# Two-layer graph network: message tiles without padding, running sums by node modulo 128 through DRAM

**Profile.** How to read it: one execution, slowest core, us unless ns; L and a number is a source line. 1 busy time by engine, 2 the same in 40 slices (tenths; PEclk the granted TensorE clock), 3 DMA queues, 4 the chain that set the end, 5 groups by cost and what they waited for, 6 DMA issues and landing times. The chain is left out here.

```text
span 9899.7 us, 121453 instructions
## 1 busy us (share of the span) xinstructions
PE 7319.0 (74%) x23227; PEld 4478.4 (45%) x23227; DVE 5752.4 (58%) x17420; ACT 3518.7 (36%) x7703; POOL 5264.5 (53%) x5387
## 2 busy tenths in 40 slices
PE   0526666666666999999998566666666658999985
PEld 0413333333333555555556333333333346666664
DVE  7966666666665433333434677777777783333335
ACT  0313343333332333333334334443433353333324
POOL 0137777777771000000243677777777746777753
PEclk9858787878777999999999777777777758999997
DMA  3234444444444000000124444444444542222229
GB/s 101 75 79 110 110 111 110 110 110 110 110 110 65 19 19 17 15 19 17 22 23 85 126 113 111 112 111 112 112 111 112 103 120 64 71 64 70 66 60 316
DMA packets 570415, 866.54 MB, mean 88 GB/s; under 512 B 203579, under 2 KB 418742, under 8 KB 569482
## 3 DMA queue, kind: packets, MB, share of 16 engines
q0 software_dynamic: 240688, 582.71, 24.9%
q1 hardware_dynamic: 302680, 254.34, 8.3%
q10 hardware_dynamic: 26626, 25.65, 0.7%
HBM read 710.67 MB, written 164.36 MB: 88 GB/s over the span
## 5 line engine op out<-in xcount | busy, mean ns | idle before, releaser
L1210 POOL DMA_INDIRECT k_arena<-htab,g1sm_src x1856 | 1826.4, 984 | 618.8 <-issue 511.3
L1314 PE MATMUL g1sm_sump<-k_arena,g1sm_to 128*128 128x264 f32 x3712 | 1589.9, 560 | 754.5 <-DVE g_acc L1473 727.2
L1210 POOL DMA_INDIRECT k_arena<-htab,g0sm_src x1856 | 1826.1, 984 | 604.3 <-issue 517.7
L1314 PE MATMUL g0sm_sump<-k_arena,g0sm_to 128*128 128x260 f32 x3712 | 1449.5, 525 | 577.8 <-DVE g_acc L1473 557.5
L1459 DVE TENSOR_TENSOR k_arena<-k_arena 128x256 f32<-128x256 f32 x3712 | 1531.6, 413 | 437.2 <-issue 290.4
L1314 PEld LDWEIGHTS g1sm_sump<-k_arena,g1sm_to 128*128 128x128 f32 x3712 | 822.6, 260 | 1467.2 <-DVE k_arena L1459 809.9
L1314 PEld LDWEIGHTS g0sm_sump<-k_arena,g0sm_to 128*128 128x128 f32 x3712 | 784.3, 247 | 1201.7 <-issue 619.4
L801 POOL DMA_INDIRECT re_rerows<-rtab,re_resrc x1024 | 995.5, 972 | 367.9 <-issue 296.8
L2292 DVE SCALAR_TENSOR_TENSOR g_acc<-f_yp,f_wgt,g_acc 128x256 f32<-128x256 f32 (+1 forms) x784 | 343.0, 479 | 1209.8 <-PE f_yp L2208 1207.0
L2081 POOL DMA_DIRECT2D x<-g_acc x25 | 19.2, 768 | 1822.9 <-DVEq L2301 1822.9
L1473 DVE TENSOR_TENSOR g_acc<-g_acc,g1sm_sump 128x264 f32 x1856 | 786.6, 424 | 208.3 <-issue 130.2
(11 more groups left out here) (461 smaller groups left out, 9199.7 us busy)
## 6 DMA issues: line engine op xcount, KB each, us to landing
z<-k_arena SPq DMA_DIRECT2D x96, 512.0 KB, 3.0
k_arena<-z SPq DMA_DIRECT2D x33, 1024.0 KB, 14.8
k_arena<-htab,g0sm_src POOLq DMA_INDIRECT x1856
k_arena<-htab,g1sm_src POOLq DMA_INDIRECT x1856
x<-g_acc POOLq DMA_DIRECT2D x48, 512.0 KB, 3.4
re_rerows<-rtab,re_resrc POOLq DMA_INDIRECT x1024
cs_zs<-z SPq DMA_DIRECT2D x16, 1024.0 KB, 15.1
htab<-g1nt_rows POOLq DMA_DIRECT2D x49, 272.0 KB, 4.1
```

Of the source, the lines that this page charges most:

```text
L1210: nc.gpsimd.indirect_dma_start(slot[a][:, u, :], None, table, bass.IndirectOffsetOnAxis(ap=src[a][:, u:u + 1], axis=0)).then_inc(landed[a] ...
L1314: nc.tensor.matmul(sump[u % BANKS][:, 0:W], to[u // LOT % RING][:, u % LOT, :], slot[a][:, u, 0:W], start=True, stop=True).then_inc(summed, 1)
```

**Timings so far.**

| | us |
|---|---|
| median of 3 runs | 9887.4 (9885.9 to 9891.9) |
| profiled execution | 9901.5, its span 9899.7 |
| edge layout | 554 to 635 |
| messages, layer 0 | 635 to 3113 |
| mixing of experts, with the router's sort | 3113 to about 5190 |
| node tables, layer 1 | to 5495 |
| messages, layer 1 | 5495 to 8015 |
| finish_and_route | 8015 to 8230 |
| expert outputs, choice | 8230 to the end |

**Task.**

```python
h = (x @ W).reshape(N, HEADS, HEAD_DIM)
e = a_src[src] + a_dst[dst]                  # then leaky_relu, slope 0.2
m = jax.ops.segment_max(e, dst, num_segments=N)
e = jnp.exp(e - m[dst])
denom = jax.ops.segment_sum(e, dst, num_segments=N)
msg = (e / denom[dst])[:, :, None] * h[src]
out = jax.ops.segment_sum(msg, dst, num_segments=N)
```

**Patch.** The tiles no longer begin at a block of nodes: tile t is simply entries 128 t to 128 t + 127 of the sorted list, so `tiles` is 225,044 / 128 rounded up to a multiple of 32: 1760, or 55 spans. An entry's target row is its node modulo 128, whatever the block. There is no `acc` block to add to; instead there is a running sum of 128 rows, `now`. For each tile the new sum is `keep` × the sum before + the tile's PSUM result, where `keep` (second word of `side`) is 0 in the rows whose node has changed. A ring of 16 such sums (`HELD` × `LOT`) is stored by SP to `sums` in DRAM, four tiles at a time. `lasts` holds for each node the tile in which its sum is complete. The next stage gathers the rows of its blocks from `sums` into `acc` with GpSimd's indirect DMAs, one per block (class `Sums`): in `mix_experts` four blocks three chunks ahead, in `finish_and_route` ten pairs ahead. The gather slots and the ring now lie in the space of `acc`, so `arena` is free earlier, and the big weights of both expert stages are loaded during the message stages. `edge_layout` is written anew, without indirect DMAs. With an odd number of spans the last one stands outside the loops.

```diff
@@ sum_messages: VectorE
-                def blocks(a, u, n):
-                    _, b = nc.values_load_multi_w_load_instructions(
-                        blk[a][0:1, u:u + n], engines=[mybir.EngineType.DVE], min_val=0, max_val=NB - 1)
-                    return b
-
-                def add(k, u, b):
-                    row = acc[:, bass.ds(b, 1), :].rearrange("p a c -> p (a c)")
+                def add(a, k, u):
+                    before = now[:, (u - 1) % (HELD * LOT), :]
                     dve.wait_ge(added, k * T + u + BANKS)
...
+                    if u % LOT == 0:
+                        s = u // LOT % HELD
+                        if u // LOT < HELD:
+                            if not isinstance(k, int) or k > 0:
+                                dve.wait_ge(held[s], k * (LOTS // HELD * 16))
+                        else:
+                            dve.wait_ge(held[s], k * (LOTS // HELD * 16) + 16 * (u // LOT // HELD))
                     dve.wait_ge(summed, k * T + u + 1 + RING * LOT)
-                    tt(row, row, sump[u % BANKS][:, 0:W], ALU.add).then_inc(added, 1)
+                    stt(out=now[:, u % (HELD * LOT), :], in0=before, scalar=keep[a][:, u:u + 1],
+                        in1=sump[u % BANKS][:, 0:W], op0=ALU.mult, op1=ALU.add).then_inc(added, 1)
@@ sum_messages: SP
                 def again(i, r):
                     a, k = r, i * 2 + r + 2
                     sp.wait_ge(landed[a], i * (16 * T) + 16 * T)
                     load_src(a, k)
-                    sp.wait_ge(added, i * (2 * T) + (r + 1) * T + BANKS)
+                    keep_lots(k - 2)
                     load_meta(a, k)
+
+                def keep_lots(k):
+                    for q in range(LOTS):
+                        sp.wait_ge(added, k * T + (q + 1) * LOT + BANKS)
+                        s = q % HELD
+                        sp.dma_start(sums[bass.ds((k * LOTS + q) * P, P), :],
+                                     now[:, s * LOT:(s + 1) * LOT, :].rearrange("p u w -> p (u w)"))\
+                          .then_inc(held[s], 16)
@@ the last spans, VectorE
-                both(0, 1, N - 1, N // 2 - 1)
+                both(0, 1, N - 2, N // 2 - 1)
                 for u in range(HEAD, T):
-                    message(1, N - 1, u)
...
+                    message(1, N - 2, u)
+                    add(1, N - 2, u - LEAD)
+                for u in range(T - LEAD, T):
+                    add(1, N - 2, u)
+                for s in range(HEAD):
+                    weigh(s, 0, N - 1, N // 2)
+                early(0, N - 1)
...
+class Sums:
+    def fetch(self, pool, blocks):
+        s = self.n % 2
+        if self.n >= 2:
+            pool.wait_ge(self.arrived[s], self.due[s])
+        for b in range(self.b, self.b + blocks):
+            self.nc.gpsimd.indirect_dma_start(self.acc[:, b, :], None, self.rows,
+                                              bass.IndirectOffsetOnAxis(ap=self.lasts[:, b:b + 1], axis=0))\
+                .then_inc(self.arrived[s], 16)
...
+    def fetch_now(self, pool, blocks):
+        self.fetch(pool, blocks)
+        s = (self.n - 1) % 2
+        pool.wait_ge(self.arrived[s], self.due[s])
+        pool.sem_inc(self.ready, 1)
@@ finish_and_route: GpSimd
             def _(pool):
+                for n in range(AHEAD):
+                    sums.fetch(pool, 2)
                 for n in range(N):
+                    if n + AHEAD < N:
+                        sums.fetch(pool, 2)
                     pool.wait_ge(h_copied, n + 1)
@@ mix_experts: GpSimd
+                sums.fetch_now(pool, CHUNK)
                 order.number()
+                for _ in range(AHEAD):
+                    sums.fetch_now(pool, CHUNK)
                 pool.wait_ge(bias_in, 32)
                 for i in range(order.chunks + 1):
+                    sums.fetch_now(pool, CHUNK)
                     store(i)
+                for i in range(order.chunks + 2 + AHEAD, NCH):
+                    sums.fetch_now(pool, CHUNK if i < NCH - 1 else LAST)
@@ edge_layout, the main chain of VectorE
+                link(ts(work, ints, NODE_MASK, None, ALU.bitwise_and))
+                link(ts(node[:, :], ints, NODE_BITS + 1, NODE_MASK, ALU.arith_shift_right, ALU.bitwise_and))
+                link(copy(here, node[:, :]))
+                link(ts(last[:, :], tiled(here)[:, :, P - 1], float(NB * P - 1), None, ALU.min))
...
+                link(tt(ends[:, :, 0, :], tiled(here), tiled(there), ALU.not_equal))
+                link(tt(ends[:, :, 1, :], tiled(here), tiled(after), ALU.not_equal))
+                link(nc.vector.tensor_reduce(cont[:, :, :], ends[:, :, :, :], AX.X, ALU.max))
...
+                dve.wait_ge(reach_in, 16)
+                link(ts(away, reach[:, 0:cols], -1.0, before[:, 0:1], ALU.mult, ALU.add))
+                link(ts(away, away, P - 1, None, ALU.bitwise_and))
+                link(tt(step, reach[:, 1:cols + 1], reach[:, 0:cols], ALU.subtract))
+                link(tt(side[:, :, 1], away, step, ALU.is_ge))
@@ gnn_two_layers
-        most = (E + NB * P + NB * (P - 1)) // P
-        tiles = -(-most // (2 * SPAN)) * (2 * SPAN)
+        most = -(-(E + NB * P) // P)
+        tiles = -(-most // SPAN) * SPAN
```

More of the change, by code:

```diff
@@ L974, in _, with edge_layout @@
                     dve.sem_inc(merge_ready, 1)
-def edge_layout(nc, K, name, keys, cols, sorted_keys, lay):
-    M = keys.shape[1]
+def edge_layout(nc, K, name, keys, cols, lay, lasts, arena):
     KB = cols // P
-    SIDE = P + 2
-    words = sorted_keys.rearrange("(w o) -> w o", o=1)
+    assert keys.shape[1] == cols and KB % 4 == 0
     with Ctx(nc, name) as c:
[L985 to L1004, removed]
-        turnp = [c.ps(f"turnp{j}", [P, 4, P]) for j in range(4)]
[L1006 to L1011, removed]
@@ new lines, in edge_layout @@
+        node, nodef = c.sb("node", [P, cols], I32), c.sb("nodef", [P, cols + 2])
+        spare = lambda q: arena[:, q * (cols + 1):q * (cols + 1) + cols]
+        work, away = spare(0).bitcast(I32), spare(1).bitcast(I32)
+        srcf, low, pads, step = (spare(q) for q in range(2, 6))
+        reach = arena[:, 6 * (cols + 1):7 * (cols + 1)]
+        ends, cont = c.sb("rowends", [P, KB, 2, P]), c.sb("cont", [P, KB, 2])
+        beside = c.sb("beside", [P, P + 2])
+        side, srcs = c.sb("side", [P, cols, 2]), c.sb("srcs", [P, cols], I32)
@@ L1016, in edge_layout @@
+        here, there, after = nodef[:, 1:cols + 1], nodef[:, 0:cols], nodef[:, 2:cols + 2]
         with nc.Block() as block:
@@ L1019, in _ @@
             def _(sp):
[L1020 to L1026, removed]
@@ L1135, in sum_messages, with take @@
-def sum_messages(nc, K, name, tiles, H, table, lay, acc, arena, beside):
+                copy = nc.vector.tensor_copy
+                ints = keys[:, :].bitcast(I32)
+                def take(g):
+                    f, k = groups[g]
+                    dve.wait_ge(turned, g + 1)
+                    copy(views[f][:, k:k + 4, :], turnp[g % 4][:, :, :]).then_inc(taken, 1)
+                link(ts(work, ints, NODE_MASK, None, ALU.bitwise_and))
+                dve.sem_inc(src_ready, 1)
+                link(nc.vector.memset(beside[:, :], 0.0))
@@ L1138, in sum_messages @@
+                link(tt(lasts, rank[:, :], quadi[:, 0:1].to_broadcast([P, NB]), ALU.bitwise_or))
+def sum_messages(nc, K, name, tiles, H, table, lay, sums, room, beside):
     W, R, D, G, T = DIM + H, DIM + 2 * H, DIM // H, H // 4, SPAN
```

380 lines of the change are left out of this document (210 added, 170 removed).

**Outcome.** The kernel now needs 1.6% less time.

| | before | changed | ratio, 95% interval |
|---|---|---|---|
| median, us | 9886.7 | 9724.8 | 0.9837 (0.982 to 0.9854) |
| span of the profiled execution, us | 9899.7 | 9721.8 | |

What follows compares the result with a forecast made beforehand. GpSimd's gathers were taken to bound layer 0, with VectorE's register loads slowing layer 1. Terms: -291 - 40 - 27 - 30 + 4 + 86 = -298 us, from 9887.4 to 9589 us; range 9470 to 9740.

Steps and rivals of the forecast that it cites:

- Bound: Message stages: GpSimd's gathers bound layer 0, 1.289 us each, 0.984 of it the instruction; VectorE's register loads slow layer 1.
- Fewer tiles: Message stages: 1760 tiles a layer instead of 1856, at 1.289 us each; -124 us in layer 0, -167 in layer 1.
- Rival (b): Message stages: gathers quicken to the undisturbed 1.25 us as VectorE's register loads go, giving 9452 us; chance 0.09.
- Rival (a), mild form: Message stages: DMA becomes the bound through the stores of sums, gathers at 1.33 us, giving 9735 us; chance 0.10.
- Stage ends: Last gather to next stage: empty padding tiles, all reading row 0, mostly go; -40 us in layer 0, -27 in layer 1.
- Edge layout: Sorted keys' store to the layout stage's end: new version without gathers takes 51.5 us instead of 81.2; -30 us.
- Storing the sums: Message stages: SP's 440 stores a layer raise the DMA share to 0.73 but cost 0 us.
- The fetch before mixing: Start of mixing: four gathers and a landing, 7 us, replace 3.8 us of other work before the first reciprocal; +4 us.
- finish_and_route: Final stage: two more gathers in each of 39 pairs, 6.0 us a pair on GpSimd, 303 us against 216.7; +86 us.
- The sum: Whole kernel: all terms together -298 us, subtracted from the median 9887.4, giving 9589 us.

Runs made afterwards that it cites:

- the narrower add: Changed kernel with the add into the running sums done for columns 64 to the end alone: 9663 us.

**Why the prediction was off by 136 us, point by point.**

- **Bound.** Right: GpSimd's queue bounds layer 0 before and both layers after. That a period is one instruction and its 0.30 us gap said so, but not what sets the length of the instruction.
- **Fewer tiles.** Right in the count, mis-sized in the price. -291 was forecast, -194 measured. The step that failed is "about +0.055 us per tile on VectorE, under GpSimd's cover", and with it "I take 0.984 since VectorE's very different load in the two stages left it unchanged". The load does set it: 0.946 us with no product running at a gather's start, 1.16 in lock step with them. The means of both layers were equal by accident. Layer 0 lost 36 us against the forecast. The kernel before without register loads shows the same loss with a fast add (period 1.309), and the narrower add gets back 10. Layer 1 lost 61; the narrower add gets back 46.
- **Rival (b)** had it that gathers get quicker because the register loads go. The run without them shows the opposite in layer 0: the loads were the breaks. In layer 1, too, taking them out brought the period only to 1.304, not to the 1.289 from which the forecast priced this layer. Its 1.25 us came only when the product left the second SBUF operand (1.257 and 1.262).
- **Rival (a), mild form.** Its time, 9735, is nearest to what was measured, for the wrong reason: gathers at 1.31 to 1.32 us, but with the stores taken away they stay there.
- **Stage ends.** -40.9 and -28.4 for -40 and -27. The reason, one row read over and over, holds for 22 and 14 us of it; the time of both ends was right partly by luck.
- **Edge layout**, -30.3 for -30, with luck: the steps listed for the new one add up to 42 us, not 46. **Storing the sums**, 0 for 0 in layer 0 and at most 16 in layer 1, at a DMA share of 0.67 where 0.73 was forecast. **The fetch before mixing**, +3.9 for +4, though 7 less 3.8 us is nearer to 3.
- **finish_and_route.** +110.6 for +86, beyond the upper end of the term (+100). The stage's order was right, its prices were low. The first store and its successors, and the end:

```profile
7761.93 0.77 POOL L1875 DMA_DIRECT2D rtab<-k_arena  x1 [4.35 <-ACT k_arena L1927]
7763.01 1.03 POOL L1879 DMA_INDIRECT rfill<-k_arena,g1fa_starti  x1 [0.31 <-issue]
7764.34 0.99 POOL L1879 DMA_INDIRECT rfill<-k_arena,g1fa_starti  x1 [0.30 <-issue]
7765.64 0.99 POOL L1587 DMA_INDIRECT g_acc<-sums,k_lasts  x1 [0.30 <-issue]
7766.93 1.46 POOL L1587 DMA_INDIRECT g_acc<-sums,k_lasts  x1 [0.30 <-issue]
7768.39 0.79 POOL L1875 DMA_DIRECT2D rtab<-k_arena  x1
...
8003.15 0.79 POOL L1875 DMA_DIRECT2D rtab<-k_arena  x1
...
8050.41 0.13 POOL L787 IOTA re_rebase<- 128x1 int32 x1 [8.56 <-POOLq L50]
```

  From the first store 38 pairs take 241.2 us, 6.35 each instead of 6.0, and the first store comes 37.3 us after the stage's start instead of 28.5: 13 + 9 us of the 25. Another 2 are that the stage before took 215.1 us between these landmarks, not the 216.7 from which the forecast subtracted. The longer pair is the gathers': in the 38 pairs one takes 1.15 us on average, where 0.95 and a gap were forecast; that is 0.4 us a pair. The gather at 7766.93 takes 1.46 us; VectorE's divide, which has two operands in SBUF, had just begun:

```profile
7766.86 0.68 DVE L1977 TENSOR_TENSOR g1fa_t<-g_acc,g1fa_rden 128x512 f32<-128x512 f32 x1
```

  Of the 98 gathers of this stage 16 begin with over 0.5 us of such an operation left, and take 1.465 us on average. VectorE waits 106.8 us for landings; that it would wait was forecast. That the hold-back lengthens the gathers here too is read from these rows; no run took it out of this stage.
- **The sum.** 97 + 25 us explain the difference between the traces (178 against 298, 120 us) to 2 us; of the other 16, 14 are that the profiled execution of before lay above the median from which I subtracted.

**What to carry to other kernels.**

The length of a GpSimd instruction in the profile is not its own price if VectorE works beside it: compare its shortest (here 0.942) with its mean, and look at what VectorE was doing when the long ones began. An edit on VectorE "under GpSimd's cover" is not free where VectorE's operations have two operands in SBUF, and making VectorE's work denser can cost GpSimd time too; moving one small operand to PSUM was worth more (204 us) than the whole change that was studied (162). Where two removals cancel, as the register loads did in the two layers, only the stages taken apart show it.

**What the runs showed of the hardware.**

- A gather on GpSimd's queue that starts while VectorE runs a product with two SBUF operands is longer by what is left of it less 0.12 us; one operand in PSUM ends this, at no cost for the VectorE operation (0.406 us on average against 0.409 to 0.414).
- The two engines lock into step: a gather takes two product-and-add pairs from start to start, 1.46 us at 0.73 a pair, 1.35 at 0.67.
- Some 230 MB of stores in each layer beside the gathers, 210 GB/s in all at a DMA share of 0.67, did not change the gathers' length in layer 0 (mean 1.005 us with and without). Their landing they may stretch: with the weights in PSUM, where VectorE idles less, the last gather of a span of layer 1 lands 3.2 us after its issue ended (median of 55 spans); in the kernel before with the same edit, which stores no sums, it is 2.2 us.
- Gathers of 128 times one row of about 1 KB loaded the DMA engines to 0.81 at 83 GB/s; spread over 128 rows, 0.38 at 100 GB/s, and the last gather landed after 2 us instead of 24.
